# Storing the sums of two blocks of C' in the first pass over the tokens and loading them in the later ones, with the opening reordered

## The diff under test

In the first of the four passes over the tokens, ScalarE's queue stores each of the 80 sums that GpSimd has made in `w_raw` to a DRAM tensor `ws_t` (256 KB each), right after `w_hi` of that step. The slot's next load waits for this store as well. In the other three passes the sum is loaded from `ws_t` with one transfer in place of two and GpSimd does not add: 240 sums, and 240 loads of `w_second`, fall away.

In the opening, the loads of parts 4 and 5 of W0 go ahead of the stores of parts 0 and 1; the first two sums of W0 parts are made by VectorE from the PSUM bank; ScalarE copies parts 2 and 3 around the split of A1 and splits them ahead of the first step; TensorE turns parts 4 and 5 right after step 1; the gathers of the B rows are issued after the fourth and sixth sums instead of the second and fourth; B0's rows are turned before and after step 2 and not both after step 1; the sum `b_half0` comes a step later; and TensorE makes 10 filler transposes fewer ahead of step 0.

```diff
--- before.py
+++ after.py
@@ -171,8 +171,22 @@
 
     SUM_TILES = [q * KH + k for q in range(NQ) if len(PRODUCTS[q % NPROD][3]) == 2 for k in range(KH)]
 
+    def has_two(g):
+        return len(PRODUCTS[(g // STEPS) % NPROD][1]) == 2
+
     def is_sum_w(g):
-        return len(PRODUCTS[(g // STEPS) % NPROD][1]) == 2
+        return has_two(g) and g // STEPS // NPROD <= PRE
+
+    def is_kept(g):
+        return has_two(g) and g // STEPS // NPROD == PRE
+
+    KEPT = [g for g in range(PRE * NPROD * STEPS, (PRE + 1) * NPROD * STEPS) if is_kept(g)]
+
+    def keeps_of(r, g):
+        return sum(gg % RAW == r and gg < g for gg in KEPT)
+
+    def kept_as(g):
+        return PRE * NPROD * STEPS + g % (NPROD * STEPS)
 
     SUM_STEPS = [0]
     for g in range(NG):
@@ -242,6 +256,7 @@
 
         v_t = nc.dram_tensor("v_t", (KT, P, DIM), fp32).ap()
         wc_t = nc.dram_tensor("wc_t", (MT, P, DIM), fp32).ap()
+        ws_t = nc.dram_tensor("ws_t", (len(KEPT), P, SW), fp32).ap()
         b0t_t = nc.dram_tensor("b0t_t", (P, KT * P), fp32).ap()
         ag_t = nc.dram_tensor("ag_t", (BATCH, P, KT * RANK), fp32).ap()
         pb_t = nc.dram_tensor("pb_t", (3, BATCH, R2, DIM // 2), fp32).ap()
@@ -381,6 +396,7 @@
         wa_loaded = [sem(f"wa_loaded{i}") for i in range(RAW)]
         wb_loaded = [sem(f"wb_loaded{i}") for i in range(RAW2)]
         w_summed = sem("w_summed")
+        w_kept = [sem(f"w_kept{i}") for i in range(RAW)]
         w_hi_ready = sem("w_hi_ready")
         w_lo_ready = sem("w_lo_ready")
         x_loaded = [sem(f"x_loaded{b}") for b in range(4)]
@@ -626,6 +642,14 @@
                     for b in range(4):
                         sp.wait_ge(out_stored[b], stores(b, PRE if i == M2 else 1) * 16)
                 sp.wait_ge(w_lo_ready, s - RAW + 1)
+                if PRE <= pl <= PRE + 1 and keeps_of(r, s) > 0:
+                    sp.wait_ge(w_kept[r], keeps_of(r, s) * 16)
+                if has_two(s) and pl > PRE:
+                    if pl == PRE + 1:
+                        first = kept_as(s)
+                        sp.wait_ge(w_kept[first % RAW], (keeps_of(first % RAW, first) + 1) * 16)
+                    sp.dma_start(w_raw[:, r, :], ws_t[KEPT.index(kept_as(s)), :, :]).then_inc(wa_loaded[r], 16)
+                    return
                 oh, dh = PRODUCTS[i][1][0]
                 col = (dh * KH + h * KS) * P
                 sp.dma_start(w_raw[:, r, :], w_t[oh * MH + m, :, col:col + SW]).then_inc(wa_loaded[r], 16)
@@ -763,11 +787,11 @@
             for b in range(BATCH // 2, BATCH):
                 load_a1(b)
             for n in PARTS_AT[-1]:
+                load_part(n + PIN)
+            for n in PARTS_AT[-1]:
                 store_part(n)
             for two in range(2, KH // 2):
                 load_x_first(two)
-            for n in PARTS_AT[-1]:
-                load_part(n + PIN)
 
             for g in range(NG):
                 q, j = divmod(g, STEPS)
@@ -897,16 +921,16 @@
                                              bass.IndirectOffsetOnAxis(ap=gather[:, layer:layer + 1], axis=0)
                                              ).then_inc(landed, 16)
 
-            for s in range(STEPS):
+            for s in range(2, STEPS):
                 (n0, n1), mm = sum_parts(s), s % 2
                 pool.wait_ge(part_copied, 2 * n1 + mm + 1)
                 if s >= RAW:
                     pool.wait_ge(w_lo_ready, s - RAW + 1)
                 nc.gpsimd.tensor_tensor(w_raw[:, s % RAW, :], v_part[:, n0 % PRAW, mm, :],
                                         v_part[:, n1 % PRAW, mm, :], ALU.add).then_inc(w_summed, 1)
-                if s == 1:
+                if s == 3:
                     gather_rows(0, b0_rows, lora_b0, b0_loaded)
-                if s == 3:
+                if s == 5:
                     gather_rows(1, b1_rows, lora_b1, b1_loaded)
 
             for th in (1, 0):
@@ -970,6 +994,8 @@
                 if s >= RING:
                     act_e.wait_ge(step_done, s - RING + 1)
                 nc.scalar.activation(flat(w_hi[:, s % RING, :, :]), w_raw[:, r, :], ACT.Copy).then_inc(w_hi_ready, 1)
+                if is_kept(s):
+                    act_e.dma_start(ws_t[KEPT.index(s), :, :], w_raw[:, r, :]).then_inc(w_kept[r], 16)
 
             def x_split_hi(q, k):
                 n = q * KH + k
@@ -1068,29 +1094,37 @@
             w_split_hi(1)
             for n in PARTS_AT[-1]:
                 split_part_hi(n)
+            n0, n1 = PARTS_AT[0]
+            for mm in range(2):
+                copy_part(n0, mm)
             act_e.wait_ge(a1_loaded, BATCH * 16)
             nc.scalar.activation(a1_hi[:, :, :, :], a1_raw[:, :, :, :].rearrange("p b k r -> p k b r"),
                                  ACT.Copy).then_inc(a1_hi_ready, 1)
-            for n in PARTS_AT[0]:
+            for mm in range(2):
+                copy_part(n1, mm)
+            for n in PARTS_AT[1]:
                 for mm in range(2):
                     copy_part(n, mm)
-            for k in range(KS, KH):
-                x_split_hi(0, k)
+            for n in PARTS_AT[0]:
+                split_part_hi(n)
 
             for g in range(NG):
                 q, j = divmod(g, STEPS)
                 pl, i = divmod(q, NPROD)
                 if g + 2 < NG:
                     w_split_hi(g + 2)
+                if g == 0:
+                    for k in range(KS, KH):
+                        x_split_hi(0, k)
                 load_second(g + 2 + RAW2)
-                for n in parts_split(g)[:1]:
+                for n in parts_split(g)[:1] if g > 1 else []:
                     split_part_hi(n)
                 for n in PART_ENDS:
                     if PART_G_AT[n] == g:
                         copy_part_g(n)
-                for n in parts_split(g)[1:]:
+                for n in parts_split(g)[1:] if g > 1 else []:
                     split_part_hi(n)
-                for n in PARTS_AT.get(g, []) if g > 0 else []:
+                for n in PARTS_AT.get(g, []) if g > 1 else []:
                     for mm in range(2):
                         copy_part(n, mm)
                 if g == 2:
@@ -1324,6 +1358,10 @@
             for n in PARTS_AT[-1]:
                 for mm in range(2):
                     dve.wait_ge(part_filled, 2 * n + mm + 1)
+                    if n == 1:
+                        dve.wait_ge(part_copied, mm + 1)
+                        nc.vector.tensor_tensor(w_raw[:, mm, :], part_bank[mm][:, :], v_part[:, 0, mm, :], ALU.add
+                                                ).then_inc(w_summed, 1)
                     nc.vector.tensor_copy(v_part[:, n, mm, :], part_bank[mm][:, :]).then_inc(part_copied, 1)
             dve.wait_ge(ids_col_loaded, 32)
             nc.vector.tensor_copy(ids_value[:, :], ids_col[:, :]).then_inc(ids_value_made, 1)
@@ -1340,28 +1378,27 @@
             dve.wait_ge(a1_hi_ready, 1)
             nc.vector.tensor_tensor(a1_lo[:, :, :, :], a1_raw[:, :, :, :].rearrange("p b k r -> p k b r"),
                                     f(a1_hi[:, :, :, :]), ALU.subtract).then_inc(a1_lo_ready, 1)
-            for k in range(KS, KH):
-                x_split_lo(0, k)
+            for n in PARTS_AT[0]:
+                split_part_lo(n)
 
             for g in range(NG + 4):
                 q, j = divmod(g, STEPS)
                 pl, i = divmod(q, NPROD)
                 if g + 2 < NG:
                     w_split_lo(g + 2)
+                if g == 0:
+                    for k in range(KS, KH):
+                        x_split_lo(0, k)
                 if (v := a_unit_at(g)) is not None:
                     a_add(v)
                 for qq, m in evictions(g):
                     if qq == M5 and m >= 2:
                         evict(qq, m)
-                for n in parts_split(g):
+                for n in parts_split(g) if g > 1 else []:
                     split_part_lo(n)
                 if g - 1 in B_AFTER:
                     for n in range(2 * (g - 1), 2 * g):
                         t_copy(n, flat(b0t_raw[:, 4 * n:4 * n + 4, :]))
-                if g == 2:
-                    dve.wait_ge(t_copied, 4)
-                    nc.vector.tensor_tensor(b_half0[:, :], flat(b0t_raw[:, 0:KH, :]), flat(b0t_raw[:, KH:KT, :]),
-                                            ALU.add).then_inc(a_pre_summed, 1)
                 if g == 3:
                     dve.wait_ge(b0t_hi_ready, 2)
                     dve.wait_ge(bias_loaded, 32)
@@ -1370,6 +1407,8 @@
                                             ALU.subtract).then_inc(b0t_lo_ready, 1)
                     nc.vector.tensor_tensor(b0t_lo[:, :, 0:P], b0t_raw[:, :, :], f(b0t_hi[:, :, 0:P]),
                                             ALU.subtract).then_inc(b0t_lo_ready, 1)
+                    nc.vector.tensor_tensor(b_half0[:, :], flat(b0t_raw[:, 0:KH, :]), flat(b0t_raw[:, KH:KT, :]),
+                                            ALU.add).then_inc(a_pre_summed, 1)
                 if g == 4:
```

(10 more changed lines are left out.)

## The computation

```python
def layer0(x, ids, W0, b0, A0, B0):      # rank 16
    return x @ W0.T + b0 + (x @ A0[ids].T) @ B0[ids].T
def layer1(x, ids, W1, b1, A1, B1):
    return x @ W1.T + b1 + 2.0 * ((x @ A1[ids]) @ B1[ids])
x = x + layer0(x, itok_B_6_15, ...)
x = x + layer1(x, itok_B_0_23, ...)
```

## Where the time went without the edit

| | |
|---|---|
| median of 3 runs | 2075.25 us (2073.71 to 2079.19) |
| the profiled execution | 2073.8 us, span 2071.8 us |
| TensorE matmul busy (PE) | 2058.7 us, 99% of the span |
| VectorE (DVE) busy | 1594.0 us, 77% |
| ScalarE (ACT) busy | 725.0 us, 35% |
| GpSimd (POOL) busy | 727.5 us, 35% |
| mean granted TensorE clock | 0.999 |
| HBM read, written | 382.75 MB, 74.45 MB: 221 GB/s over the span |

### Its profile

One profiled execution on the slowest core, in us unless ns is written; L12 is line 12 of the kernel. 1 busy time (PEld: TensorE's weight loads), 2 busy tenths in 40 slices (PEclk: granted clock), 3 DMA queues, 4 the chain that ended last, 5 costly groups with the idle time before them and its releaser, 6 DMA issues.

```text
span 2071.8 us, 27937 instructions
## 1 busy us (share of the span) xinstructions
PE 2058.7 (99%) x9416; PEld 1711.9 (83%) x9416; DVE 1594.0 (77%) x2183; ACT 725.0 (35%) x1291; POOL 727.5 (35%) x519
## 2 busy tenths in 40 slices
PE   8999999999999999999999999999999999999999
PEld 7888888888888888888888888888888888888887
DVE  6688967877888787778778667877687876777886
ACT  6562323333233333333333333333333333333332
POOL 3145315451405542213544122544040545131453
PEclk9999999999999999999999999999999999999999
DMA  9887658985747895746896656797564789574776
GB/s 352 268 287 222 203 159 265 290 281 165 236 116 231 251 311 170 214 121 219 235 323 193 201 153 180 214 302 265 156 202 135 219 270 315 146 218 121 219 219 193
DMA packets 284666, 458.04 MB, mean 221 GB/s; under 512 B 27244, under 2 KB 90732, under 8 KB 284012
## 3 DMA queue, kind: packets, MB, share of 16 engines
q1 hardware_dynamic: 216808, 331.97, 51.7%
q10 hardware_dynamic: 67428, 122.19, 19.3%
q0 software_dynamic: 288, 2.10, 0.2%
HBM read 382.75 MB, written 74.45 MB: 221 GB/s over the span
## 4 chain that ended last, share of the span: by engine, by line
PE 89%; DVE 3%; DMA 1%; issue 1%; POOL 0%; ACT 0%; DVEq 0%; ACTq 0%; POOLq 0%
PE acc L1651 28%; PE acc L1662 28%; PE acc L1657 28%; PE h_acc L1555 2%; PE h_acc L1551 2%; PE acc L1565 1%; DMA w_second<-v_t 1%; PE h_acc L1554 1%; DVE w_lo L1134 1%; DMA w_raw<-v_t 0%; DVE c_acc L1242 0%; DVE x_sum L1149 0%; DVE vp_lo L1129 0%; DVE xop_lo L1160 0%; POOL w_raw L935 0%
## 5 line engine op out<-in xcount | busy, mean ns | idle before, releaser
L935 POOL TENSOR_TENSOR w_raw<-w_raw,w_second 128x512 f32<-128x512 f32 x464 | 660.2, 1424 | 1211.7 <-DMA w_second<-wc_t 702.5
L1134 DVE TENSOR_TENSOR w_lo<-w_raw,w_hi 128x512 fp32r<-128x512 f32 x672 | 584.8, 873 | 413.4 <-ACT w_hi L972 411.1
L972 ACT ACTIVATE w_hi<-w_raw 128x512 fp32r<-128x512 f32 x672 | 424.2, 632 | 1225.1 <-PE acc L1662 1059.9
L1651 PE MATMUL acc<-xop_hi,w_hi 128*128 128x512 f32 x2688 | 724.4, 390 | 1.9 <-DVE c_out L1291 1.2
L1657 PE MATMUL acc<-xop_lo,w_hi 128*128 128x512 f32 x2688 | 722.6, 390 | 0.0
L1662 PE MATMUL acc<-xop_hi,w_lo 128*128 128x512 f32 x2688 | 722.2, 390 | 0.3 <-DVE w_lo L1134 0.2
L1662 PEld LDWEIGHTS acc<-xop_hi,w_lo 128*128 128x128 f32 x2688 | 503.4, 188 | 105.0 <-DVE w_lo L1134 1.0
L1651 PEld LDWEIGHTS acc<-xop_hi,w_hi 128*128 128x128 f32 x2688 | 502.3, 188 | 105.5 <-ACT w_hi L972 2.9
L1657 PEld LDWEIGHTS acc<-xop_lo,w_hi 128*128 128x128 f32 x2688 | 503.5, 188 | 103.8 <-DVE xop_lo L1160 0.3
L1160 DVE TENSOR_TENSOR xop_lo<-x_sum,xop_hi 128x512 fp32r<-128x512 f32 x240 | 158.5, 680 | 3.8 <-ACT xop_hi L988 3.0
L1149 DVE TENSOR_TENSOR x_sum<-x_in 128x512 f32<-128x512 f32 x160 | 155.3, 970 | 0.7
(11 more groups left out here) (117 smaller groups left out, 1026.5 us busy)
## 6 DMA issues: line engine op xcount, KB each, us to landing
w_raw<-wc_t SPq DMA_DIRECT2D x448, 256.0 KB, 3.7
w_second<-wc_t ACTq DMA_DIRECT2D x320, 256.0 KB, 4.3
w_raw<-v_t SPq DMA_DIRECT2D x208, 256.0 KB, 4.2
w_second<-v_t ACTq DMA_DIRECT2D x144, 256.0 KB, 4.8
x_in<-x_t SPq DMA_DIRECT2D x128, 256.0 KB, 5.8
out_t<-c_out SPq DMA_DIRECT2D x128, 256.0 KB, 5.1
w_part<-w_t SPq DMA_DIRECT2D x32, 512.0 KB, 7.6
v_t<-v_part SPq DMA_DIRECT2D x32, 512.0 KB, 7.8
```

Of the source, the lines that this page charges most:

```text
L935: nc.gpsimd.tensor_tensor(w_raw[:, r, :], w_raw[:, r, :], w_second[:, n % RAW2, :], ALU.add if sign > 0 else ALU.subtract).then_inc(w_summ ...
L972: nc.scalar.activation(flat(w_hi[:, s % RING, :, :]), w_raw[:, r, :], ACT.Copy).then_inc(w_hi_ready, 1)
L1134: nc.vector.tensor_tensor(flat(w_lo[:, s % RING, :, :]), w_raw[:, s % RAW, :], f(flat(w_hi[:, s % RING, :, :])), ALU.subtract).then_inc(w_ ...
L1651: nc.tensor.matmul(bank[:, :], w_hi[:, s % RING, kk, :], xop_hi[:, place, :], start=(k == 0), stop=False)
```

## Measured

New time over old: 1.0053, so slower.

| | before | after |
|---|---|---|
| median of 6 runs | 2076.34 us (2073.71 to 2079.19) | 2087.36 us (2085.19 to 2089.9) |
| ratio | | 1.0053, 95% interval 1.0042 to 1.0063 |
| the profiled execution, its span | 2073.8, 2071.8 us | 2089.9, 2087.9 us |

The change makes the kernel 0.53% slower, about 11 us. The profiled pair differs by 16 us: the profiled run before is among the quickest of its kernel (2073.71 to 2079.19 us) and the one after is the slowest of its own, so the place of the loss is read from the profiles and its size from the ratio.

A forecast was written before the change was run, and what follows sets the result against it. The prediction took TensorE to bound the kernel, busy 2058.7 of 2071.8 us. From 2075 us it took 2 off for the opening and added 5 for the stores: 2078 us, with outer outcomes of about 2068 and 2092 us.

The forecast's parts named there:

- TensorE bounds the kernel: Whole kernel: TensorE busy 2058.7 of 2071.8 us; all idle time, 13.1 us, caps the gain.
- removing 240 sums and 240 loads buys about nothing: Later token passes: the removed sums of 1.42 us and loads lie off the path in already full passes.
- The reordered opening gains 2 us net: Opening: parts 4 and 5 loaded ahead remove most of 3.8 us of idle time and low clock; 2 us off net.
- a wait for the B0 gather: Opening: gather issued some 12 us later, landing at about 32 us, so TensorE may wait for it before step 2.
- The stores cost 5 us: M7 and M6, pass's end: up to 24 us late less 5.3 us; 5 us taken from the lower end.
- the cycle of a `w_raw` slot: Pass's end: store 6.8, load 5.5 and sum 1.42 us make 13.7 us, against 10.7 us for four steps of matmuls.
- loads of x would slip: Pass's end: x loads can slip, the reason given for taking 5 us from the lower end.
- A slot that is held through its store makes the loads late: `w_raw` slots: each goes through store, load and sum before it is full again, 13.7 us at the pass's end.
- The total of 2078 us: Whole kernel: 2075 less 2 us for the opening plus 5 us for the stores.
- the two outermost outcomes: Whole kernel: about 2068 us with half of all idle time removed and no store stall; about 2092 us with stalls.
- Its likeliest outcome: Whole kernel: no change beyond 0.3%, called the likeliest single outcome.
- The upper end: M7 and M6: the full 13.7 us cycle holds over both products and the clock falls with the stalls, about 2092 us.

## Afterwards

### Why the prediction was right in its range and wrong in its sizes

The main cause of the measured 11 us is the traffic of the added stores, in the one stretch of 80 us where the DMA engines were already nearly full. In the last two products of the first token pass, M7 and M6, the two weight loads of each step meet the loads of the next tokens and the output stores; the DMA share was 0.90 at 300 GB/s there and became 0.97 at 333 GB/s, and TensorE, without a gap before, idled 7.8 us of 80. Storing another 256 KB tile at the same places, with no load waiting for it, made the kernel 0.41% slower (0.28 to 0.54), about 8.5 us. Delaying the loads into the slots by one step, without any store, made it 0.17% slower (0.07 to 0.26), about 3.5 us. The stores of the sums alone, which do both, gave 0.57% (0.41 to 0.74), about 11.8 us. And with the 32 sums of those two products left out of the change, the kernel was as fast as before: 1.0001 (0.9991 to 1.0011).

Point by point:

- TensorE bounds the kernel, and removing 240 sums and 240 loads buys about nothing: right. In 282 us of the later token passes 1245 matmuls are done before and after, while GpSimd's busy time there fell from 89.6 us to none and the DMA share from 0.68 to 0.49.
- The reordered opening gains 2 us net: wrong. With the opening alone changed the time was 1.0002 of before (0.9993 to 1.0012), 0.4 us slower. The 2.1 us for which TensorE waited for a part of W0 did go. In its place TensorE waits 3.6 us for the low half of a part (3.2 us with the opening alone). VectorE could start it only at 25.0 us, after 3.5 us of waiting for ScalarE's high half, and then took 3.78 us for what takes 1.22 at the median. GpSimd made two sums at the same time, in 2.50 us, which is about the difference. After the wait the granted clock in the changed kernel is 0.60 over 7 us and 0.87 over the next 5. That makes 2 x (0.40 x 7 + 0.13 x 5) = 6.9 us at half clock, 1.2 GHz, against 2 x 0.36 x 4.7 = 3.4 us before. The profile with the opening alone changed has 0.96 over the first 40 us, like the kernel before, so the longer stretch at half clock is not shown to come from the new order. The rows below are of the changed kernel: TensorE's wait in 0 to 60 us, VectorE's low halves in 0 to 40 us (durations in ns, min/median/max), and what GpSimd did at 25 us (start, us). The prediction had feared a wait for the B0 gather instead, and there was none: the gather was issued at 24.1 us, the two gathers took 8.8 and 9.5 us to land, and TensorE reaches the rows at 34.2 us.

```profile
PE acc L1547 <- DVE vp_lo L1163: 3.6, 1, 3.6
```

```profile
L1163 DVE TENSOR_TENSOR vp_lo<-v_part,vp_hi x6: 1210/1217/3779, 14.4 to 37.8; 128x1024 fp32r<-128x1024 f32 x6
```

```profile
25.22 2.50 POOL L929 TENSOR_TENSOR w_raw<-v_part 128x512 f32<-128x512 f32 x2
```

- The stores cost 5 us: the place was right, the last two products of the pass, and the size was wrong. The prediction set the cycle of a `w_raw` slot (store, load, sum: 13.7 us) against 10.7 us of matmuls in four steps. Over eight such rounds, less the 5.3 us by which `w_hi` is made ahead, that gives 19 us. It then took 5 us as the lower end, but its own sum does not give 5. With a store of 4.5 us the cycle is 11.4 us, eight rounds are 5.6 us late, and less the same 5.3 us that is nearly nothing. So the 5 us were a choice, made on the hope that loads of x would slip; these are issued in order on the same queue as the loads of `w_raw`. In the changed kernel the stores took 5.3 us on average in M7 and 5.7 in M6. From the `w_hi` of one step to that of four steps later it took 11.8 us in M7 (11.1 before) and 13.7 us in M6 (11.5 before). The long cycle thus held over one of the two products, and the lag grew by 11.3 us over the last three products of the pass.
- A slot that is held through its store makes the loads late: this is seen, but it is the smaller part when taken alone. In the changed kernel the load into a slot is issued 4.0 us after the slot's `w_lo` in M6, where it was 0.1 us before, and then takes about as long as before (6.3 and 6.4 us). With that hold and no added transfers the loads got shorter, 5.2 us in M6, and the kernel lost 3.5 us; with the transfers and no hold it lost 8.5 us. The prediction took the durations of transfers as given and put at nothing what 80 more would do to the others: with the transfers alone a load of `w_raw` went from 6.0 to 9.4 us at the median.
- The total of 2078 us was 9.4 us short: the stores cost some 7 us more than the 5 forecast (11.8 us alone), and the opening some 2.4 us more than its gain of 2. The measured 2087 us lies between the two outermost outcomes that the prediction priced, about 2068 and 2092 us. Its likeliest outcome, no change beyond 0.3%, missed: 0.53% (0.42 to 0.63). That the span between them held the result is in part luck. The upper end came from the full cycle over both products, without the longer transfers, and the cycle of 13.7 us in M6 came from a shorter store than forecast (5.7 us for 6.8) and a longer load (6.3 us for 5.5).

On DMA the Trainium skill says, in "DMA: Bandwidth & Descriptors", section "Issuing engines are not separate DMA queues", that transfers issued by different engines don't get DMA engines of their own. The trace agrees: with other tiles stored on ScalarE's queue, and no load waiting for them, loads on SyncE's queue went from 6.0 to 9.4 us.

How the two costs share the loss is not settled closely. 8.5 and 3.5 us add up to the 11.8 us of both, but with intervals of 5.8 to 11.2, 1.5 to 5.4 and 8.5 to 15.4 us. The delay by a step was 2.7 us in M7 and 3.1 in M6, while the change's own hold is 2.9 and 4.0 us, so its share may be somewhat larger than 3.5 us. Nor are the two independent, as the hold is itself as long as a store takes in that traffic. Each store also takes ScalarE's queue 0.33 us to issue, in the change and in the run with other tiles stored, and no run shows that cost by itself. And the profiles of the stores alone and of the other tiles stored have a granted clock of 0.98 over the 80 us, which is half clock for some 3 us and takes about 1.6 us from TensorE; in the changed kernel's profile it stayed at 1.00. A kernel with more slots of `w_raw` was not tried.

### What to carry to other kernels

Before adding transfers to save others later, look at the DMA share in the stretch where they are added, not at the mean: here 0.90 in one stretch of 80 us set the cost, and the saving fell in passes whose TensorE had no idle time. In that case leave the full stretch out; keeping 48 of 80 sums cost nothing that could be measured. The share alone does not decide: from 740 to 780 us it was 0.95 before and 0.98 after, and TensorE had no idle time. Only 6 stores were issued there, the first at 764 us, and what made the difference was not tested. And take the durations of transfers in a nearly full stretch as a lower bound of what they will be with more of them, since loads went from 6.0 to 9.4 us when the share went from 0.90 to 1.00.

### What the runs showed of the hardware that was not expected

- Copying 256 KB from DRAM to DRAM cost about twice as much time as storing 256 KB from SBUF at the same 80 places: 17.2 us (13.5 to 21.0) against 8.5 us (5.8 to 11.2), though both write the same bytes. The copies all read the same 256 KB, and whether that or the form made the difference was not tested.
- A stop of TensorE costs more than its idle time. After the idle time of 1.63 us at 1097.8 us in the changed kernel, the first matmul takes 0.50 us and the next starts 0.34 us after it instead of 0.23: 0.11 us more. The idle time is counted from the end of the last matmul, 0.39 us after its start, where otherwise the next would have started after 0.23: 0.16 us more. Ten stops in 1030 to 1110 us make some 2.7 us of the 3.3 us between 7.8 us of idle time and 11.1 us of work not done.
- VectorE got faster when GpSimd's sums were gone: its subtraction for `w_lo` took 873 ns on average before and 776 after, and in all VectorE was busy 128 us less. In "SBUF — State Buffer", section "Who interferes with whom", the Trainium skill says that a VectorE instruction with two inputs in SBUF contends with a GpSimd instruction that reads SBUF; the trace agrees: in the changed kernel a VectorE subtraction that began at 25.0 us, just ahead of two GpSimd sums (25.2 to 27.7 us), took 3.78 us instead of the median's 1.22, longer by about the 2.50 us of the two sums. As TensorE was the limit, the 128 us bought no time.
